# Attention and feed-forward block: six moves in the order of instructions around the second norm, the first up blocks and the down slabs

## The edit

The transposes of a row tile's normalised rows move one product later: each pair of transposes follows the first half-product of the tile after next. On ACT, the high part of the first up block is made before that of the row sum T1, the high part of down slab 0 at the end of pair 0 and not in pair 1, and the high part of down slab 14 at the start of the last step of the last pair and not behind it. On DVE, the low part of the row sum T4 is made ahead of two additions of the same step.

```diff
--- before.py
+++ after.py
@@ -96,7 +96,8 @@
 
     single = [(what, r, ROW_SLABS[a][1], (p0 + a,)) for a in range(4) for r in range(RT)]
     at = {(r, eh): (what + "_last", r, eh, (p0 + 4 + 2 * eh, p0 + 5 + 2 * eh)) for r in range(RT) for eh in range(2)}
-    paired = [[at[0, 0], at[1, 0], at[0, 1], at[1, 1]]] + [[at[r, 0], at[r, 1]] for r in range(2, RT)]
+    paired = [[at[0, 0], at[1, 0], at[0, 1], at[1, 1], at[2, 0]]] + [
+        [at[r, 1], at[r + 1, 0]] for r in range(2, RT - 1)] + [[at[RT - 1, 1]]]
     return single, paired
 
 
@@ -1419,8 +1420,8 @@
                 if g[:3] == ("exp", 3, 1):
                     row_block_hi("T2", 5)
                     row_block_hi("T3", 3)
+                    up_hi(0, 0)
                     row_block_hi("T1", 7)
-                    up_hi(0, 0)
 
 
             act.wait_ge(s_mm, C_FFN)
@@ -1431,10 +1432,13 @@
                     if n == 0:
                         act.wait_ge(s_up, 7 * p + 1)
                         act.activation(F_FIRST, UB[0][:, 0:HALF], ACT.Copy).then_inc(s_first_p, 1)
-                    if n == 0 and p == 1:
-                        down_hi(0, C_DOWN)
                     if n < 5 or not last:
                         up_hi(p + (n >= 5), (n + 2) % 7)
+                    if n == 6 and p == 0:
+                        down_hi(0, C_DOWN)
+                    if n == 6 and last:
+                        act.wait_ge(s_up, 7 * F_PAIRS - 1)
+                        down_hi(2 * F_PAIRS - 2)
                     if n in F_TILES:
                         hidden_hi(p, n, list(F_TILES).index(n))
                     if n == 3 and p == 0:
@@ -1448,9 +1452,7 @@
                         down_hi(2 * p, down_done(p - 1, RT))
                     if n == 4 and last:
                         down_hi(2 * F_PAIRS - 3)
-            act.wait_ge(s_up, 7 * F_PAIRS - 1)
-            for d in (2 * F_PAIRS - 2, 2 * F_PAIRS - 1):
-                down_hi(d)
+            down_hi(2 * F_PAIRS - 1)
             for r, eh in DOWN_LAST:
                 if eh == 1:
                     sqrt_var(r, B + RT + r)
@@ -1918,6 +1920,8 @@
                         up_combine(p, 2, n, F_FIRST, F_FIRST, ALU.add)
                     if n == 3:
                         up_combine(p, 3, n, F_U3, F_U, ALU.add)
+                    if n == 4 and p == 0:
+                        row_block_step("T4")
                     if n == 4:
                         up_combine(p, 4, n, F_SUM, F_U3, ALU.add)
                         up_combine(p, 5, n, F_U, F_U, ALU.add)
@@ -1927,8 +1931,6 @@
                         up_combine(p, 6, n, F_SUM, F_U3, ALU.subtract)
                     if n == 6:
                         up_combine(p, 7, n, F_SUM, F_U, ALU.add)
-                    if n == 4 and p == 0:
-                        row_block_step("T4")
                     groups = woven(p, n)
                     for i in range(max(len(groups), 2)):
                         if i < len(groups):
```

## The program it belongs to

```python
def _layernorm(x): m, v = x.mean(-1), x.var(-1); return (x - m) / sqrt(v + 1e-5)   # 8 x 112 rows of 1024

q = _layernorm(x) @ Wq                                  # 32 heads of 128
k, v = concat([ctx, _layernorm(x)]) @ Wk, ... @ Wv      # 4 key/value heads, 375 + 112 keys
x = x + softmax(q @ k.T / sqrt(128)) @ v @ Wo

h = _layernorm(x)
shared = (relu(h @ up_w) ** 2) @ down_w                 # 1024 -> 2048 -> 1024
w = sum(top_k(h @ gate_w, 2))
routed = ((h @ fc1_w @ expert_w) * w) @ fc2_w           # 1024 -> 512 -> 512 -> 1024
x = x + (_layernorm_ffn(shared + routed) * ln_gamma + ln_beta)
```

## The kernel as it stood

| | |
|---|---|
| measured time, median of 3 | 1752.73 us |
| profiled execution, its own time | 1752.77 us |
| its span | 1751.0 us |
| PE busy | 1727.8 us (99%) |
| DVE busy | 962.9 us (55%) |
| POOL busy | 961.4 us (55%) |
| ACT busy | 692.2 us (40%) |
| granted TensorE clock, mean | 0.998 |

### Profiler output for the unedited kernel

How to read it: one execution, slowest core, us unless ns; L and a number is a source line. 1 busy time by engine, 2 the same in 40 slices (tenths; PEclk the granted TensorE clock), 3 DMA queues, 4 the chain that set the end, 5 groups by cost and what they waited for, 6 DMA issues and landing times.

```text
span 1751.0 us, 24837 instructions
## 1 busy us (share of the span) xinstructions
PE 1727.8 (99%) x8613; PEld 1517.8 (87%) x8613; DVE 962.9 (55%) x1495; ACT 692.2 (40%) x1350; POOL 961.4 (55%) x785
## 2 busy tenths in 40 slices
PE   9999999999999999999999999999999999999997
PEld 8888998889999988988988898889888988888886
DVE  3521112634434357875887677767656364555567
ACT  3221112234343357733773477347512223332330
POOL 2546452235555548874767576736534245565557
PEclk9999999999999999999999999999999999999999
DMA  9888886256768658844773476334222212111223
GB/s 285 264 281 277 273 283 220 85 165 208 234 201 268 216 196 295 284 138 133 246 226 120 146 248 209 120 101 148 89 73 90 79 36 67 55 61 49 68 97 136
DMA packets 196567, 296.31 MB, mean 169 GB/s; under 512 B 19216, under 2 KB 158736, under 8 KB 195600
## 3 DMA queue, kind: packets, MB, share of 16 engines
q1 hardware_dynamic: 196496, 295.41, 51.5%
HBM read 197.10 MB, written 98.27 MB: 169 GB/s over the span
## 4 chain that ended last, share of the span: by engine, by line
PE 89%; DMA 4%; POOL 2%; DVE 2%; issue 1%; ACT 1%; SPq 1%; POOLq 0%; DVEq 0%; ACTq 0%
PE bank L1970 28%; PE bank L1971 28%; PE bank L1972 28%; PE bank L2187 5%; DMA tile_region<-in_ctxT 1%; DMA k_ctx_scratch<-small_region 1%; DMA slab_raw<-in_wkv 1%; DMA weight_sums_scratch<-slab_raw 1%; DMA slab_raw<-in_slabs 0%; DMA mid_region<-k_latents_scratch 0%; DMA small_region_unrounded<-in_slabs 0%; PE bank L2309 0%; PE bank L2013 0%; PE bank L2042 0%; POOL slab_raw L1034 0%
## 5 line engine op out<-in xcount | busy, mean ns | idle before, releaser
L951 POOL TENSOR_TENSOR tile_region<-tile_region,small 128x487 f32<-128x487 f32 x224 | 220.9, 1023 | 70.7 <-DVE small L1593 70.4
L1970 PE MATMUL bank<-mid_region 128*128 128x488 f32 (+4 forms) x532 | 219.1, 412 | 0.9 <-DVE mid_region L1648 0.5
L1972 PE MATMUL bank<-mid_region 128*128 128x488 f32 (+4 forms) x532 | 199.5, 375 | 0.0
L1971 PE MATMUL bank<-mid_region 128*128 128x488 f32 (+4 forms) x496 | 185.8, 375 | 0.0
L1970 PE MATMUL bank<-mid_region,act_region 128*125 128x512 f32 (+3 forms) x448 | 174.8, 390 | 0.8 <-POOL mid_region L1046 0.7
L1972 PE MATMUL bank<-mid_region,act_region 128*125 128x512 f32 (+3 forms) x448 | 174.3, 389 | 0.0
L1225 ACT ACTIVATE tile_region<-bank,small 128x487 f32<-128x487 f32 x224 | 153.5, 686 | 29.8 <-DVE small L1597 29.8
L1971 PE MATMUL bank<-mid_region,act_region 128*125 128x512 f32 (+3 forms) x418 | 162.7, 389 | 0.0
L935 POOL TENSOR_TENSOR slab_split<-slab_raw,slab_split 128x512 fp32r<-128x512 f32 x64 | 87.3, 1367 | 130.4 <-ACT slab_split L1180 130.4
L1257 ACT ACTIVATE mid_region<-bank 125x512 fp32r<-125x512 f32 x224 | 136.5, 612 | 56.1 <-PE bank L2187 56.1
L1597 DVE TENSOR_REDUCE small<-bank 128x1 f32<-128x487 f32 x224 | 145.7, 652 | 22.8 <-PE bank L1972 22.8
(11 more groups left out here) (243 smaller groups left out, 4332.7 us busy)
## 6 DMA issues: line engine op xcount, KB each, us to landing
slab_raw<-in_slabs SPq DMA_DIRECT2D x112, 256.0 KB, 3.6
q_scratch<-y_region SPq DMA_DIRECT2D x16, 1792.0 KB, 8.1
mid_region<-q_scratch SPq DMA_DIRECT2D x32, 896.0 KB, 6.8
slab_raw<-in_slabs SPq DMA_DIRECT2D x37, 512.0 KB, 3.4
weight_sums_scratch<-slab_raw SPq DMA_DIRECT2D x32, 512.0 KB, 5.2
v_scratch<-slab_split SPq DMA_DIRECT2D x8, 1536.0 KB, 8.1
slab_raw<-weight_sums_scratch SPq DMA_DIRECT2D x48, 256.0 KB, 4.5
mid_region<-v_scratch SPq DMA_DIRECT2D x32, 384.0 KB, 3.2
```

Source lines behind the costliest of these rows:

```text
L951: pool.tensor_tensor(PR[i][:, 0:KEYS], PR[i][:, 0:KEYS], rrow[:, i:i + 1].broadcast_to([P, KEYS]), ALU.mult).then_inc(s_pn, 1)
L1970: pe.matmul(out_ap, w[0], a[0], start=first, stop=False)
L1971: pe.matmul(out_ap, w[0], a[1], start=False, stop=False)
L1972: return pe.matmul(out_ap, w[1], a[0], start=False, stop=last)
```

## Forecast, written ahead of the run

TensorE (PE), busy 99% of the span, was taken to set the time. Removed waits of 0.5 + 0.6 + 1.3 + 1.7 + 0.7 = 4.8 us gave 1752.7 - 4.8 = 1747.9, stated as 1748.1 us; range 1746.6 to 1751.0.

## On the chip

Change in run time: -0.43%.

The changed kernel takes 1745.62 us (median of 6 executions, 1744.32 to 1746.88), the kernel before in the same comparison 1753.57 us (6 executions, 1750.38 to 1754.63). The ratio is 0.9957, 95% interval 0.9946 to 0.9969, so the change makes the kernel faster by 5.4 to 9.5 us.

The account below looks back on a forecast made before the run.

Parts of the forecast that it names:

- down slab 0: Down product: its high part, moved ahead of pair 1's first product, comes about 2.4 us sooner, removing a 1.7 us wait.
- slab 14: Down product: made in a pause of ScalarE, it removes the other wait of the down slab group, 0.7 us.
- T4: Row sum: its low part, ahead of two VectorE additions, starts about 2.0 us earlier, removing TensorE's 1.3 us wait.
- the first transposes: First row tile: a product of about 2.7 us now precedes its transposes, removing their 0.5 us wait for normalised rows.
- the first up blocks: First up weight block: its high part no longer held back on ScalarE for a later row sum, removing a 0.6 us wait.
- the sum: All places together: the removed waits, each at its listed length, give 0.5 + 0.6 + 1.3 + 1.7 + 0.7 = 4.8 us.
- the most that could be won: TensorE from 1150 us on: the gain is bounded by the listed waits, 5.7 us together.
- fc1's wait: Before fc1's first product: 0.9 us expected to stay, the slab's low part standing on GpSimd behind row tile 5's beta addition.
- New waits: Whole kernel: small new waits, for which the forecast was put at 1748.1 instead of 1747.9 us.
- banks held by slab copies: ScalarE slab copies ahead of transpose evictions hold banks about 1 us longer in six row tiles: 1755 us; slower 0.03.

## Looking back

### Why the prediction had the right moves and too small a sum

**The main cause.** The change removes four waits of TensorE, shortens a fifth from 0.74 to 0.09 us and lets two products start in step that started late without a listed wait; a wait that goes gives back more than its listed length. Counted from one matmul start to the next, the stage from the last output projection to the last matmul went from 482.70 to 476.28 us, 6.42 us, while the five listed waits add up to 4.76 us. With only T4's low part and down slab 0's high part moved, it took 479.26 us; with only the other moves, 479.81 us; the two gains, 3.44 and 2.89 us, make up the whole.

**Which waits go: right, with two of them misplaced.** The forecast was that the first transposes, the first up blocks, T4 (a row sum), down slab 0 and slab 14 each lose their wait (0.5, 0.6, 1.3, 1.7 and 0.7 us), because another engine makes what TensorE needs in a better order. Four are gone from the trace and the fifth is down to 0.09 us. Two of them stood one product further on than the forecast had them: the 0.6 us before the second up product, not the first, and the 0.7 us before down slab 15, whose parts are made behind slab 14's. The moves helped them as they cleared the queue of ScalarE and GpSimd ahead of them.

**What a wait is worth: wrong.** The step that failed is the sum, 0.5 + 0.6 + 1.3 + 1.7 + 0.7 = 4.8 us, which took each term at its listed length; 6.42 us were measured in the traces. The forecast even took the length of all listed waits together, 5.7 us with the one that was to stay, as the most that could be won, and the gain lies above it. A listed wait begins where the matmul before it is shown to end, 0.39 us after its start, although in an unbroken stream the next one starts 0.23 us after it: 0.16 us more are lost there. The first matmul after the wait then holds up the second by about another 0.1 us (next start after 0.31 instead of 0.20 us at T4). T4's wait, listed with 1.30 us, was worth 1.57 us; slab 0's 1.68 was worth 1.90; the second up product's 0.56 was worth 0.79. The wait before the first fc1 product, which the change leaves, fits too: listed with 0.90 us, it gave back 1.14 us when one further move on GpSimd removed it. The first transposes' 0.48 was worth 0.83, of which 0.69 lies at the wait. The trace shows 0.39 us of duration at a spacing of 0.23 us. This agrees with the Trainium skill, "TensorE: Matmul & The Clock Gate", section "Step-by-step: what each phase is for": the drain of one matmul overlaps the fill of the next, which only a stream can hide.

**Two terms left out.** Two products started late without a listed wait, and the forecast had nothing for them. The first up product started late, 0.46 us after the last matmul before it instead of 0.23 us, because GpSimd finished its low part at 1426.49 and the product began at 1426.63. Only 0.07 us of this is an empty stretch, too short to be seen among the waits, but together with the slow matmuls behind it it cost 0.35 us, and with the high part of the first block made earlier it is gone. GpSimd took 2.62 us over that low part, where one takes 1.29 us alone, so the order on ScalarE is not shown to be the only reason. Down slab 14 started 0.16 us late, 0.15 us after GpSimd had finished its low part; in step it gave 0.25 us. Slab 15's wait, 0.74 us as listed, gave only 0.68 us, as part of it is left. Together 0.35 + 0.93 us came from these places, where the forecast had 0.7.

**fc1's wait stays: right.** The forecast put it down to a weight slab's low part standing on GpSimd behind the addition of beta to a row tile. It stayed, 0.87 us before and 0.90 us after. With that low part made first, it was gone and the stage took 475.14 instead of 476.28 us.

**New waits: hardly any.** The forecast allowed 0.2 us for them and named banks held by slab copies as the way to a slower kernel. ScalarE's copies of fc1 slabs stand ahead of the transposes' evictions in one row tile and not in six: two copies take 1334.27 to 1336.28, and the evictions begin at 1336.19, 2.17 us after the first transpose and not 0.64 us as in the tile before. No row tile shows a wait of PE.

**What isn't the change.** The measured difference of medians is 7.95 us. Of the 1.5 us above the 6.42 us, none can be given to the change: the unchanged kernel run against itself reached the last output projection 0.67 us earlier than in its first trace, five kernels with the same code up to there reached it anywhere from 1255.64 to 1257.78 us, and over 29 later executions the kernel before has a median of 1752.38 us, with which the difference is 6.8 us. The range reached down to 1746.6 us; 1752.73 - 6.42 = 1746.3 us already lies under it. In the two profiled executions, 1752.77 and 1745.41 us, 7.36 us apart, 6.42 us lie in the stage, 0.85 us ahead of the last output projection, where the kernels are the same, and about 0.1 us elsewhere; so part of the distance to the range is luck of the first stage.

### What to carry to other kernels

Count a removed TensorE wait from start to start of the matmuls around it, not by its listed length: here that added 0.2 to 0.3 us to most waits, and with two late starts that were not listed as waits the gain was 6.42 us where 4.76 us were listed. A late start shows as a spacing above that of its neighbours; look at the product ahead of a wait as well, as it may hang on the same queue. When TensorE is busy 99% of the span, such small waits are what is left, and they can add up without interplay, as they did here (3.44 and 2.89 us alone, 6.42 together). For differences of some microseconds, compare a stretch between two matmuls inside the trace, which repeated to a hundredth of a microsecond in two traces of the same kernel here, and not the whole time, whose first stage moves by two.

### What the runs showed of the hardware that was not expected

GpSimd and VectorE slow each other, each way round. The square of a hidden tile, 128 x 448 from two tiles in SBUF, takes VectorE 0.61 to 0.62 us alone; in the changed kernel one of them falls together with GpSimd's low part of down slab 0, which takes its usual 2.40 us, and takes 2.46 us. Timelines of the changed kernel, GpSimd and then VectorE:

```profile
1462.29 2.40 POOL L1047 TENSOR_TENSOR mid_region<-tile_region,mid_region 128x1024 fp32r<-128x1024 f32 x1 [1.87 <-ACT mid_region L1383]
```

```profile
1456.59 0.62 DVE L1905 SCALAR_TENSOR_TENSOR tile_region<-tile_region 128x448 f32<-128x448 f32 x1
...
1462.71 2.46 DVE L1905 SCALAR_TENSOR_TENSOR tile_region<-tile_region 128x448 f32<-128x448 f32 x1 [0.87 <-ACT tile_region L1393]
```

GpSimd's own additions of 128 x 512 take 1.29 us alone, and the one at 1414.96 takes 3.03 us beside two VectorE additions of 128 x 1792 (2.01 and 2.43 us). The Trainium skill, "GPSIMD Engine Reference", section "8. Key points", says that the two share their SBUF interfaces and contend when a VectorE instruction has two SBUF inputs; the rows agree. VectorE's additions that read a bank keep 0.61 to 0.62 us beside it. In the changed kernel no wait of PE follows from these two. In the kernel before, the same effect stands right ahead of two late products. GpSimd's low parts of the first two up blocks took 2.62 and 2.21 us, each partly beside VectorE operations of 128 x 1792 on SBUF tiles, where such a low part takes 1.29 us alone, and PE began each product 0.14 us after its low part was done (1426.49 and 1426.63, 1432.53 and 1432.67):

```profile
1423.87 2.62 POOL L1040 TENSOR_TENSOR act_region<-slab_raw,act_region 128x512 fp32r<-128x512 f32 x1 [4.21 <-ACT act_region L1372]
...
1430.32 2.21 POOL L1040 TENSOR_TENSOR tile_region_rounded<-slab_raw,slab_split 128x512 fp32r<-128x512 f32 x1 [0.81 <-ACT slab_split L1372]
```

So the order on ScalarE was not the only reason for these two; that either would have been in time without the overlap was not tested.
